# Wide attention: probability tiles summed by accumulating DMAs, the keys' low parts computed on GpSimd

**Profiler page.** The page is one execution under the profiler, slowest core; times in us unless marked ns, Lnnn a source line. Parts: engine busy times, 40 slices in busy tenths (PEclk is TensorE's granted clock), DMA queues, the critical chain, the costliest instruction groups (busy, mean ns, idle before and its releaser), DMA issues.

```text
span 4144.3 us, 58225 instructions
## 1 busy us (share of the span) xinstructions
PE 3533.8 (85%) x21696; PEld 1355.0 (33%) x21696; DVE 3129.3 (76%) x4559; ACT 2271.2 (55%) x2759; POOL 2389.2 (58%) x1280
## 2 busy tenths in 40 slices
PE   6868999999999998668878888888788888889999
PEld 2332222222222443223333333333333333334444
DVE  5768888888885477777778768878778778788652
ACT  4658888888888447433444434444444434444432
POOL 3216565656653030456777767778677668679910
PEclk7969999999999998788999989999999989999999
DMA  4220020020001024000000000000000001002100
GB/s 123 49 48 1 1 33 1 2 33 1 2 4 45 4 99 172 13 18 22 26 23 25 25 23 24 27 24 25 24 25 25 23 22 28 21 24 94 33 2 5
DMA packets 74048, 126.54 MB, mean 31 GB/s; under 512 B 9875, under 2 KB 26341, under 8 KB 73093
## 3 DMA queue, kind: packets, MB, share of 16 engines
q1 hardware_dynamic: 73772, 122.82, 10.6%
HBM read 88.15 MB, written 34.64 MB: 30 GB/s over the span
## 4 chain that ended last, share of the span: by engine, by line
PE 56%; DVE 27%; issue 6%; ACT 3%; POOL 3%; DMA 0%; SPq 0%; DVEq 0%; POOLq 0%; ACTq 0%
PE PS L2405 13%; PE PS L1646 9%; PE PS L2379 7%; DVE k_xn L2672 7%; PE PS L1591 6%; DVE att_k_lo L2637 6%; DVE att_top_piece L2605 5%; PE PS L2334 5%; PE PS L1623 3%; DVE att_top_piece L1878 3%; POOL att_total L2254 2%; PE PS L2352 2%; PE PS L546 1%; PE PS L340 1%; PE PS L559 1%
## 5 line engine op out<-in xcount | busy, mean ns | idle before, releaser
L2254 POOL TENSOR_TENSOR att_total<-att_total,att_prob 128x1024 f32<-128x1024 f32 x597 | 1560.4, 2614 | 564.0 <-ACT att_prob L2532 506.2
L2532 ACT ACTIVATE att_prob<-PS 128x1024 f32<-128x1024 f32 x816 | 793.9, 1022 | 808.7 <-PE PS L2379 706.6
L2605 DVE TENSOR_REDUCE att_top_piece<-PS 128x1 f32<-128x512 f32 (+1 forms) x1560 | 965.5, 663 | 275.1 <-PE PS L2334 271.8
L1878 DVE TENSOR_REDUCE att_top_piece<-PS 128x1 f32<-128x512 f32 (+1 forms) x1459 | 905.0, 664 | 131.1 <-PE PS L1591 125.6
L1781 ACT ACTIVATE att_prob<-PS 128x1024 f32<-128x1024 f32 (+2 forms) x912 | 892.4, 1004 | 174.1 <-PE PS L1623 171.2
L2405 PE MATMUL PS<-att_prob,att_vals 128*64 128x512 f32 x3264 | 886.7, 668 | 5.1 <-issue 4.2
L2334 PE MATMUL PS<-att_k_top,att_q_top 64*128 64x512 bf16 (+1 forms) x1664 | 339.7, 405 | 394.6 <-DVE att_top_piece L2605 386.0
L1646 PE MATMUL PS<-att_prob,cross_Vst 128*32 128x256 f32 (+1 forms) x5544 | 506.6, 431 | 1.9
L1493 POOL TENSOR_TENSOR att_stage<-att_stage,att_run 128x512 f32<-128x512 f32 x150 | 190.6, 1271 | 402.2 <-ACT att_stage L1760 401.9
L2379 PE MATMUL PS<-att_q_hi,att_k_hi 64*128 64x512 f32 x1632 | 407.2, 495 | 5.3 <-ACT att_prob L2532 3.1
L1591 PE MATMUL PS<-cross_Kstack,cross_Qmax 49*128 49x512 bf16 (+1 forms) x1664 | 324.8, 388 | 94.8 <-DVE att_top_piece L1878 33.4
(11 more groups left out here) (322 smaller groups left out, 3542.8 us busy)
## 6 DMA issues: line engine op xcount, KB each, us to landing
att_vals<-values SPq DMA_DIRECT2D x192, 256.0 KB, 2.6
values<-att_prob SPq DMA_DIRECT2D x14, 1024.0 KB, 4.1
values<-cross_Vall SPq DMA_DIRECT2D x10, 1024.0 KB, 4.2
cross_Kstack<-kparts SPq DMA_DIRECT2D x36, 204.0 KB
f_w<-in_f_w SPq DMA_DIRECT2D x24, 256.0 KB, 3.5
kparts<-cross_Vst SPq DMA_DIRECT2D x24, 128.0 KB, 1.8
att_vals<-values SPq DMA_DIRECT2D x16, 192.0 KB, 2.3
k_ctxT<-in_ctxT SPq DMA_DIRECT2D x1, 2448.0 KB
```

What stands on the lines that cost most here:

```text
L1878: dve.tensor_reduce(top_piece[:, n % 2, s * QT + qt, c:c + 1], PS[:, banks[item][s], 0:w], AX, ALU.max).then_inc(dve_freed, 1)
L2254: pool.tensor_tensor(so_far, so_far, prob[0:rows, j % RING, :, :], ALU.add).then_inc(summed, 1)
L2532: act.activation(prob[:, j % RING, :, :].rearrange("p a b -> p (a b)"), PSf[:, b:b + 2 * HALF], ACT.Exp, scale=scale).then_inc(exped, 1)
L2605: dve.tensor_reduce(top_piece[:, n % 2, s * QT + qt, c:c + 1], PS[:, bank_of(item, s), 0:w], AX, ALU.max).then_inc(dve_freed, 1)
```

**Old kernel.**

| | before |
|---|---|
| median of 3 runs | 4142.78 us (4134.08 to 4148.15) |
| the profiled execution | 4146.02 us, span 4144.3 us |
| PE busy, whole span | 3533.8 us (85%) |
| DVE busy | 3129.3 us (76%) |
| POOL busy | 2389.2 us (58%) |
| ACT busy | 2271.2 us (55%) |
| mean granted PE clock | 0.933 |

**Task.**

```python
def _L1_xattn_ref(query, context, w_q, w_kv, w_out, b_out):
    NUM_HEADS, HEAD_DIM, INNER = 16, 64, 1024
    SCALE = HEAD_DIM ** (-0.5)
    q = query @ w_q
    k, v = jnp.split(context @ w_kv, 2, axis=-1)
    ...
    scores = jnp.einsum('bhqd,bhkd->bhqk', q, k) * SCALE
    attn = jax.nn.softmax(scores, axis=-1)
    out = jnp.einsum('bhqk,bhkd->bhqd', attn, v)
    return out.transpose(0, 2, 1, 3).reshape(B, NQ, INNER) @ w_out + b_out

x = x + _L0_attn_ref(_layernorm(x), ...)           # causal self-attention, 16 heads of 8
x = x + _L0_xattn_ref(_layernorm(x), ctx_768, ...) # cross-attention, 16 heads of 8
x = x + _L0_ffn_ref(_layernorm(x), ...)            # 8 experts
x = x + _L1_attn_ref(_layernorm(x), ...)           # attention over heads
x = x + _L1_xattn_ref(_layernorm(x), ctx_768, ...) # the wide attention: the change is here
x = x + _L1_ffn_ref(_layernorm(x), ...)            # 8 experts
```

**Modification.** In units 0 to 14, the tiles with index 1 modulo 3 from 4 to 46 (15 of a unit's 51) are added by DMAs that GpSimd issues: the first of a unit copies its tile of `prob` into the second sum, now called `total_apart`, and the next 14 accumulate into it, each after the one before has landed. VectorE adds tiles only in the last unit, as before. GpSimd adds the other 36 tiles of such a unit (40 before). The subtraction that leaves a key chunk's low part (13 chunks a pair of heads) is done by GpSimd, not VectorE, and stands earlier in the order of the work.

```diff
--- before.py
+++ after.py
@@ -2037,9 +2037,6 @@
     order = first + [item for items in zip(early, whole, late) for part in items for item in part] + last_items
 
 
-    def dve_adds(j):
-        return j % KT % (2 if j // KT == LAST else 4) == (1 if j // KT == LAST else 3) and 7 <= j % KT
-
     hi_of, lo_of = [[] for _ in range(STEPS // 2)], [[] for _ in range(STEPS // 2)]
     for f in range(KF):
         if f >= 2:
@@ -2050,7 +2047,7 @@
         for item in items:
             if item[0] == "k":
                 hi_of[r + 1].append(item)
-                lo_of[next(i for i in range(r + 2, r + 6) if dve_adds(2 * i - 2) or dve_adds(2 * i - 1))].append(item)
+                lo_of[r + 2].append(item)
     first_hi, first_lo = [("k", 0, 0), ("k", 0, 1)], [("k", 0, 0)]
     hi_number = {item: i + 1 for i, item in enumerate(first_hi + [item for items in hi_of for item in items])}
     lo_number = {item: i + 1 for i, item in enumerate(first_lo + [item for items in lo_of for item in items])}
@@ -2105,11 +2102,23 @@
     filled_count = {item: i + 1 for i, item in enumerate(order)}
 
 
-    sum_count, by_pool, by_dve = [], 0, 0
+    def dve_adds(j):
+        return j // KT == LAST and j % KT % 2 == 1 and 7 <= j % KT
+
+    def dma_adds(j):
+        return j // KT < LAST and j % KT % 3 == 1 and 4 <= j % KT <= 46
+
+    sum_count, by_pool, by_dve, by_dma = [], 0, 0, 0
     for j in range(STEPS):
-        by_pool, by_dve = by_pool + (not dve_adds(j)), by_dve + dve_adds(j)
-        sum_count.append(by_dve if dve_adds(j) else by_pool)
-    dve_sums = [len([j for j in range((n + 1) * KT) if dve_adds(j)]) for n in range(UNITS)]
+        if dma_adds(j):
+            by_dma += 16
+        elif dve_adds(j):
+            by_dve += 1
+        else:
+            by_pool += 1
+        sum_count.append(by_dma if dma_adds(j) else by_dve if dve_adds(j) else by_pool)
+    dma_sums = [16 * len([j for j in range((n + 1) * KT) if dma_adds(j)]) for n in range(UNITS)]
+    dve_sums = len([j for j in range(STEPS) if dve_adds(j)])
 
     def bank_of(item, s=0):
         return first_bank[item] + s if item in first_bank else SIDE + (place[item] + s) % BANKS
@@ -2133,7 +2142,7 @@
         wk, wq, wo, ones_wide = wide.wk, wide.wq, wide.wo, m.sb("ones_wide", [P, DH2])
         prob, total = m.sb("prob", [P, RING, 2, HALF]), m.sb("total", [P, 2, 2, HALF])
         top_piece, top = m.sb("top_piece", [P, 2, 2 * QT, MF]), m.sb("top", [P, QT, P])
-        total_dve = flat(xn[:, :, :]).rearrange("p (s q) -> p s q", s=2)
+        total_apart = flat(xn[:, :, :]).rearrange("p (s q) -> p s q", s=2)
         sums = m.sb("sums", [P, HALF])
         bo = sums[:, 0:D]
 
@@ -2166,7 +2175,7 @@
             m.sem("pieces_set"), m.sem("tile_copied"), m.sem("tile_merged"), m.sem("run_taken"))
         vals_loaded = [m.sem(f"vals_loaded{i}") for i in range(VBUFS)]
         scored, exped, pv_done = m.sem("scored"), m.sem("exped"), m.sem("pv_done")
-        summed, dve_summed = m.sem("summed"), m.sem("dve_summed")
+        summed, dve_summed, dma_summed = m.sem("summed"), m.sem("dve_summed"), m.sem("dma_summed")
         folded, inverted, scaled, out_copied = m.sem("folded"), m.sem("inverted"), m.sem("scaled"), m.sem("out_copied")
         bias_added, stored = m.sem("bias_added"), m.sem("stored")
 
@@ -2222,16 +2231,30 @@
             def fold(n):
 
                 pool.wait_ge(summed, sum_count[n * KT + KT - 1])
-                pool.wait_ge(dve_summed, dve_sums[n])
-                pool.tensor_tensor(total[:, n % 2, :, :], total[:, n % 2, :, :], total_dve, ALU.add).then_inc(folded, 1)
+                if n < LAST:
+                    pool.wait_ge(dma_summed, dma_sums[n])
+                else:
+                    pool.wait_ge(dve_summed, dve_sums)
+                pool.tensor_tensor(total[:, n % 2, :, :], total[:, n % 2, :, :], total_apart, ALU.add).then_inc(folded, 1)
 
             def scale_out(n):
                 pool.wait_ge(inverted, (n + 1) * SLICES)
                 pool.wait_ge(out_copied, n + 1)
                 pool.tensor_tensor(outU[:, n % 2, :], outU[:, n % 2, :], sums[:, :], ALU.mult).then_inc(scaled, 1)
 
+            def leave_lo(item):
+                c, p = chunk(item[2]), item[1]
+                pool.wait_ge(hi_rounded, hi_number[item])
+                pool.tensor_tensor(k_lo[p % 2][:, c], k_step[p % 2][:, c], k_hi[p % 2][:, c].bitcast(F32),
+                                   ALU.subtract).then_inc(lo_left, 1)
+
+            for item in first_lo:
+                leave_lo(item)
             for j in range(STEPS):
                 n, kt = j // KT, j % KT
+                if j % 2 == 0:
+                    for item in lo_of[j // 2]:
+                        leave_lo(item)
                 if n >= 1 and kt == scale_at(n):
                     scale_out(n - 1)
                 if n == LAST - 1 and kt == 8:
@@ -2241,7 +2264,19 @@
                     net.set_constants(pool)
                 if n == LAST and kt == NET["root"]:
                     net.root(pool, 0)
-                if kt == 0 or dve_adds(j):
+                if dma_adds(j):
+
+                    pool.wait_ge(exped, j + 1)
+                    if sum_count[j] > 16:
+                        pool.wait_ge(dma_summed, sum_count[j] - 16)
+                    if n >= 1 and not dma_adds(j - 3):
+                        pool.wait_ge(folded, n)
+                    now = prob[:, j % RING, :, :]
+                    if not dma_adds(j - 3):
+                        pool.dma_start(total_apart, now).then_inc(dma_summed, 16)
+                    else:
+                        pool.dma_start(total_apart, now, accum_op=ALU.add).then_inc(dma_summed, 16)
+                if kt == 0 or dve_adds(j) or dma_adds(j):
                     continue
                 rows = P if kt < KT - 1 else LAST_ROWS
                 so_far = total[0:rows, n % 2, :, :]
@@ -2527,7 +2562,8 @@
                 act.wait_ge(scored, j + 1)
                 if j >= RING:
                     act.wait_ge(pv_done, j - RING + 1)
-                    act.wait_ge(dve_summed if dve_adds(j - RING) else summed, sum_count[j - RING])
+                    act.wait_ge(dma_summed if dma_adds(j - RING) else dve_summed if dve_adds(j - RING) else summed,
+                                sum_count[j - RING])
                 b = 2 * (j % 2) * HALF
                 act.activation(prob[:, j % RING, :, :].rearrange("p a b -> p (a b)"), PSf[:, b:b + 2 * HALF], ACT.Exp,
                                scale=scale).then_inc(exped, 1)
@@ -2631,12 +2667,6 @@
                     rows = flat(x[:, n % HALVES * QT:(n % HALVES + 1) * QT, :])
                     dve.tensor_tensor(rows, rows, PS[:, bank_of(item), :], ALU.add).then_inc(dve_freed, 1)
 
-            def leave_lo(item):
-                c, p = chunk(item[2]), item[1]
-                dve.wait_ge(hi_rounded, hi_number[item])
-                dve.tensor_tensor(k_lo[p % 2][:, c], k_step[p % 2][:, c], k_hi[p % 2][:, c].bitcast(F32),
-                                  ALU.subtract).then_inc(lo_left, 1)
-
             def invert(n, i):
 
                 dve.wait_ge(negated, negated_count[("s", n)])
@@ -2656,20 +2686,16 @@
             dve.wait_ge(ones_set, 2)
             for item in first:
                 side(item)
-            for item in first_lo:
-                leave_lo(item)
-
             def add(j):
                 n, kt = j // KT, j % KT
                 dve.wait_ge(exped, j + 1)
                 now = prob[:, j % RING, :, :]
                 if kt == 7:
-                    if n >= 1:
-                        dve.wait_ge(folded, n)
-                    dve.tensor_copy(total_dve, now).then_inc(dve_summed, 1)
+                    dve.wait_ge(folded, n)
+                    dve.tensor_copy(total_apart, now).then_inc(dve_summed, 1)
                 else:
                     dve.wait_ge(dve_summed, sum_count[j] - 1)
-                    dve.tensor_tensor(total_dve, total_dve, now, ALU.add).then_inc(dve_summed, 1)
+                    dve.tensor_tensor(total_apart, total_apart, now, ALU.add).then_inc(dve_summed, 1)
 
             for j in range(0, STEPS, 2):
                 for item in early[j // 2]:
@@ -2679,8 +2705,6 @@
                         add(i)
                     if i >= 0 and i % KT == KT - 1:
                         copy_out(i // KT)
-                for item in lo_of[j // 2]:
-                    leave_lo(item)
                 for i in (j, j + 1):
                     if i >= KT and i % KT in slices(i // KT):
                         invert(i // KT - 1, slices(i // KT).index(i % KT))
```

**Outcome.** The kernel now needs 10.0% less time.

| | before | after |
|---|---|---|
| median | 4138.94 us (4134.08 to 4148.15, 4 runs) | 3727.19 us (3725.45 to 3729.32, 4 runs) |
| ratio, 95% interval | | 0.9003 (0.8984 to 0.9022) |
| span of the profiled execution | 4144.3 us | 3723.7 us |
| PE busy, whole span | 85% | 91% |
| DVE busy | 76% | 68% |

The kernel is 412 us faster.

The account below looks back on a forecast made before the run. PE's floor of about 127 us, with GpSimd close behind at 122, was to bound a unit at 131 to 132 us, 12 less than 144; over 15 units 180 us, so 3960 us, range 3860 to 4180.

Parts of the forecast that it names:

- TensorE's floor: Wide attention, per unit: 118 us PE busy at granted clock 0.94 plus 9 us of issue, about 127 us.
- two engines nearly full: Wide attention: PE at about 127 us and GpSimd at about 122, waiting in turns, give 131 to 132 us a unit.
- VectorE's relief: Per unit, ten sums, one copy and 6.5 low parts leave DVE, together 42 us, leaving it at 71 us.
- GpSimd was forecast at 122 us: Per unit: 103 us after losing four sums and gaining 6.5 subtractions, plus fifteen DMA issues and in-order waits.
- The way to the other side: Issue plus wait holds GpSimd over 2.7 us, or an accumulating DMA takes over 8.5 us; slower, chance 0.23.

**Why the forecast fell short.**

**The direction was right, and that the gain comes through VectorE; the gain was forecast at 180 us and was 412.** The main cause of the gain: in the kernel before, VectorE did a sum of a probability tile and a key chunk's low part back to back, about 5 us (2.20 and 2.76 on average) in which it reduced no maximum, and TensorE, whose next matmul for a maximum waits for a bank that such a reduction frees, stopped for up to 4.0 us. Whichever of the two is taken from VectorE, the pair is gone: low parts to GpSimd alone 3791 us, sums to DMAs alone 3796 us, of 4139 before and 3727 with both. Keeping all work on VectorE and only never putting the two into one turn (a turn is two tiles) gave 3894 us, some 250 of the 412 us. Putting VectorE's sums two by two, with the low parts gone, brought 3791 back to 4110 us.

The trace of the kernel before shows one such stall in its timeline (start, length, operation, idle time before it in brackets):

```profile
3005.54 2.60 DVE L2672 TENSOR_TENSOR k_xn<-k_xn,att_prob 128x1024 f32<-128x1024 f32 x1
...
3008.06 2.85 DVE L2637 TENSOR_TENSOR att_k_lo<-att_k_step,att_k_hi 128x512 fp32r<-128x512 f32 x1
...
3010.83 0.68 DVE L2623 TENSOR_TENSOR att_k_step<-PS,att_k_raw 128x512 f32<-128x512 f32 x1
...
3012.25 0.39 PE L2334 MATMUL PS<-att_k_top,att_q_top 64*128 64x512 bf16 x2 [3.26 <-DVE att_top_piece L2605]
```

The sum (2.60 us) and the low part (2.85 us) end at 3010.9 us, and TensorE's maxima start at 3012.25, after 3.26 us without work.

**The step that failed most: TensorE's floor.** A unit is one pair of heads for 512 queries; it took 144.3 us before and 116.1 after, and 131 to 132 us were forecast. The forecast took TensorE's 118 us busy a unit from the trace, noted that its clock could rise but priced that at nothing, and added 9 us of issue time from the chain: a floor of 127 us, and 4 to 5 us more for two engines nearly full. All of these terms were too high. TensorE's busy time fell to 109.0 us with the same matmuls (a matmul with the values lasts 605 ns on average, 669 before), and its idle time, issue included, to 7.1 us. The 118 us were measured at a granted clock of 0.94; after, it is 1.00. That is 9.5 of the 28 us gained a unit. The windows view of the kernel before shows the clock around the stall above:

```profile
core 0: us, PE busy (x) PEld busy (x) DVE busy (x) ACT busy (x) POOL busy (x), PEclk, DMA share, GB/s
3005.00:3013.00 8.00, 4.74 (x26) 1.91 (x24) 7.97 (x9) 3.50 (x5) 7.71 (x3) 1.00 0.12 33
3013.00:3021.00 8.00, 8.00 (x42) 3.48 (x40) 4.58 (x7) 3.06 (x4) 2.26 (x2) 0.79 0.01 2
```

In the 8 us with the stall TensorE works 4.74 us at full clock; in the 8 us behind it, it is busy throughout and is granted 0.79, so part of the stretch runs at 1.2 in place of 2.4 GHz. Here the stall is paid as waiting and again behind it. Not every stall has a slow stretch behind it, nor every slow stretch a long stall just before: cut into pieces of 8 us, 54 of the 150 pieces of this stage were granted under 0.97. With VectorE's work the same, but its two long operations apart, 3 of 150 were, the whole stretch was at 1.00, and TensorE's work was 111.2 us a unit. Over 1200 us, the kernels whose longest wait for VectorE was 3.6 us or more were granted 0.92 to 0.95, those with 2.9 us or less 0.99 to 1.00; but the first also left TensorE idle for more of the time in all, and no run tells the length of the stalls from their sum. What the clock alone gives, with the stalls left in, stays open too: two filler matmuls a turn left it at 0.94 and made the kernel 2.2% slower.

**VectorE's relief was summed right and read wrongly.** 42 us a unit were to go, 40.1 went. But the forecast weighed each engine's busy time against the others' and had no term for which of VectorE's operations stand together. With the same fifteen tiles added by VectorE in place of the DMAs, it was busy 102.2 us a unit, 11.7 less than before, and the kernel took 3801 us. With the DMAs summing and the low parts left on VectorE, it was busy 87.1 us and the kernel took 3796 us; with the low parts on GpSimd and VectorE's eleven sums kept, 95.0 us and 3791 us. So between 87 and 102 us the amount changed next to nothing. Only with neither kind of operation left on VectorE did the last 64 to 74 us go, down to 3727; whether by the amount or because no long operation was left, no run tells.

**GpSimd was forecast at 122 us and measured 105.4, as much as before.** The subtraction was sized right (1.27 against 1.40 us), the issue too high (0.87 us against 1 to 1.5: 13 us a unit, where 19 were allowed for issues and waits). GpSimd's sums were taken at their old 2.60 us and last 2.44 (33 a unit: 5 us); with VectorE's sums still there they took 2.57, and the waits for the DMA before were under 1 us a unit. The groups' sum is also a few us above the busy time, as neighbouring operations overlap a little. So the extra 4 to 5 us for "two engines nearly full" had no ground: with the DMAs left out, GpSimd fell by 12 us a unit and the time only from 3727 to 3715 us.

**The durations of VectorE's operations were not their own.** The forecast read 2.20 and 2.76 us as prices. A low part of 512 columns took 2.76 us and one of 260 columns 2.59; on GpSimd the same two take 1.40 and 0.73. With GpSimd's sums made half as wide and nothing else changed, VectorE's sums took 1.46 us, its low parts 1.68, and the kernel 3794 us. The trace of the kernel before has the low part's own price too: the first one, at 1680.69 us, before GpSimd's sums begin, took 0.69 us, and a subtraction of the same size with one input in PSUM took 0.68 us in the midst of them:

```profile
1680.69 0.69 DVE L2637 TENSOR_TENSOR att_k_lo<-att_k_step,att_k_hi 128x512 fp32r<-128x512 f32 x1 [2.42 <-ACT att_k_hi L2518]
...
L2623 DVE TENSOR_TENSOR att_k_step<-PS,att_k_raw 128x512 f32<-128x512 f32 x47 | 32.1, 684 | 70.0 <-ACT att_k_top L2504 70.0
```

So VectorE's operations with both inputs in SBUF wait while GpSimd's run. The Trainium skill says this in "SBUF — State Buffer", section "Who interferes with whom": a VectorE instruction with two SBUF inputs contends with a GpSimd instruction that reads SBUF, and the one that comes second is blocked. The traces agree, with 2.76 us against 0.69. So the change also ended a wait that made each pair longer, and that fits the run with GpSimd's shorter sums: it kept the pairs, each lasting 3.1 us in place of 5.0, TensorE's longest wait for VectorE fell from 4.0 to 1.9 us, and the kernel gained 347 us.

**The way to the other side was real, but one step away.** The forecast named a DMA that outlasts three tiles. It lands in 4.6 us and is issued in 0.9, against 6.8 us for three tiles. With every second tile by DMA, where two tiles last 4.5 us at that pace and landing and issue come to 5.5, the landings hold 68.5% of the chain and the kernel takes 3971 us. The Trainium skill's "DMA: Bandwidth & Descriptors", section "Anatomy of one DMA — SWDGE (gpsimd) path", fits about 2.0 us plus bytes / 436e3, an estimate of 3.2 us for 512 KB: the plain copy that opens each unit's sum landed in 3.0 us, which agrees, the accumulating ones in 4.7.

**What to carry to other kernels.**

Where an in-order engine waits for another through few buffers, look in the timeline for the longest run of the second engine's operations that don't serve the first, not at its busy share: spreading two operations of some 2.5 us over two turns of the loop was worth 6% here, and cost nothing. Before taking a busy time as a floor, look at the clock it was measured at, and before taking a duration as a price, compare two sizes of the same operation, or the same operation where the other engines are idle: nearly equal durations for unequal sizes (2.76 us for 512 columns and 2.59 for 260) were the mark of a wait here. When both parts of a change gain nearly the whole by themselves, they remove one and the same thing, and one of them may do.

**What was not expected of the hardware.**

- An accumulating DMA of 512 KB within SBUF lands in 4.7 us (median, 4.5 the least), a plain copy of the same tile in 3.0 us; the issue holds GpSimd 0.87 and 0.60 us. The 225 of them, 512 KB each, cost the kernel about 12 us beside busy engines, a difference not clear of the noise.
- A subtraction of 128 x 512 on VectorE with both inputs in SBUF took 0.69 us before GpSimd's sums began and 2.76 us on average beside them.
- VectorE's copy of 128 x 1024 in float32 took 1.87 us before and 0.79 us when GpSimd's sums were half as wide, though it has only one input in SBUF.
- With the same work on every engine, keeping VectorE's two long operations apart moved TensorE's granted clock from 0.94 to 1.00 over 1200 us: 3 of 150 pieces of 8 us were under 0.97, where 54 had been.
